# A fourth early slot of experts, uneven weight halves and another order of loads in a decoder block

## The edit

A fourth early slot takes the first 128 tokens of the second expert, again in plain fp32, and the table of slots gives that expert 128 entries fewer for the main slots. The halves of `wraw` are no longer equal: the first holds W1 and W2 (2816 columns), the second W3 (1536 columns), so that the fourth slot's gate and up products need the first half only. The rows of the first main slots (`slot_rows_in(0)`) are issued ahead of the second expert's second half. The loads of the third expert wait for the fourth early slot too. The order of the work in the drain is rewritten on every engine: the splits of the first expert's weights and `slot_table` change places, and two VectorE queue ends get a wait.

```diff
--- before.py
+++ after.py
@@ -20,7 +20,8 @@
 NEG = -1e38
 BIG = 1e18
 EPS = 1e-5
-EARLY = 3
+EARLY = 4
+FIRST = 3
 E = 8
 FH = 352
 KF = 3
@@ -220,24 +221,25 @@
                             wait_prev(eng, s["m_y"], k - 2)
                         eng.wait_ge(wraw_in[half], 16 * nxt + 16)
                     for q in (2 * half, 2 * half + 1):
-                        a = q * WQ
-                        hi = wexp[:, bass.ds(other, 1), 0, a:a + WQ].rearrange("p o n -> p (o n)")
-                        lo = wexp[:, bass.ds(other, 1), 1, a:a + WQ].rearrange("p o n -> p (o n)")
+                        a, b = cut[q], cut[q + 1]
+                        hi = wexp[:, bass.ds(other, 1), 0, a:b].rearrange("p o n -> p (o n)")
+                        lo = wexp[:, bass.ds(other, 1), 1, a:b].rearrange("p o n -> p (o n)")
                         if eng is nc.scalar:
-                            nc.scalar.activation(hi, wraw[:, a:a + WQ], ACT.Copy).then_inc(s["whi_ok"], 1)
+                            nc.scalar.activation(hi, wraw[:, a:b], ACT.Copy).then_inc(s["whi_ok"], 1)
                         elif q % 2 == (eng is nc.gpsimd):
                             eng.wait_ge(s["whi_ok"], 4 * nxt + q + 1)
-                            eng.tensor_tensor(lo, wraw[:, a:a + WQ], hi.bitcast(F32), ALU.subtract).then_inc(wlo_ok[q % 2], 1)
-
-
+                            eng.tensor_tensor(lo, wraw[:, a:b], hi.bitcast(F32), ALU.subtract).then_inc(wlo_ok[q % 2], 1)
+
+
+        cut = (0, W12 // 2, W12, W12 + (WE - W12) // 2, WE)
         turn_of = ((2, 3, 0, 1), (0, 1, 2, 3))
 
         def rest_of(eng, e, q):
             eng.wait_ge(s["whi_ok"], 4 * e + turn_of[e].index(q) + 1)
             if e == 1:
                 eng.wait_ge(s["proj_ps"], B)
-            eng.tensor_tensor(wexp[:, e, 1, q * WQ:(q + 1) * WQ], wraw[:, q * WQ:(q + 1) * WQ],
-                              wexp[:, e, 0, q * WQ:(q + 1) * WQ].bitcast(F32), ALU.subtract).then_inc(wlo_ok[q % 2], 1)
+            eng.tensor_tensor(wexp[:, e, 1, cut[q]:cut[q + 1]], wraw[:, cut[q]:cut[q + 1]],
+                              wexp[:, e, 0, cut[q]:cut[q + 1]].bitcast(F32), ALU.subtract).then_inc(wlo_ok[q % 2], 1)
 
         pos = [5 * D]
 
@@ -286,7 +288,7 @@
                 if e == 0:
                     pool.wait_ge(s["table_in"], 16)
                 if e == 11:
-                    pool.wait_ge(s["first_in"], 16)
+                    pool.wait_ge(s["first_in"], 32)
                 pool.wait_ge(s["dest_ok"], g + 1)
                 pool.wait_ge(s["wt_ok"], 2 * g + 2)
                 for k in range(2):
@@ -381,31 +383,33 @@
                     scatter(k - 3)
                 if M2:
                     split_next(nc.gpsimd, k)
+            split_o(14)
             enter(9)
             y_rows(12)
-            split_o(14)
             enter(10)
             add_ctx(13)
             gather_early(0)
             y_rows(13)
-            add_ctx(14)
             gather_early(1)
             split_o(15)
+            add_ctx(14)
+            y_rows(14)
             gather_early(2)
             enter(11)
-            y_rows(14)
             add_ctx(15)
             enter(12)
+            gather_early(3)
             y_rows(15)
-            scatter_early(0)
             enter(13)
             enter(14)
+            scatter_early(0)
             enter(15)
             scatter_early(1)
             first_gather()
+            second_gather()
             scatter_early(2)
-            second_gather()
             third_gather()
+            scatter_early(3)
             pool.wait_ge(s["x2_out"], 16 * 11)
             pool.wait_ge(s["x2_late"], 16 * (B - 11))
             pool.wait_ge(s["spare_out"], 32)
@@ -442,8 +446,8 @@
 
             def load_half(e, half):
 
-                a = 2 * half * WQ
-                sp.dma_start(wraw[:, a:a + 2 * WQ], w_moe[e][:, a:a + 2 * WQ]).then_inc(wraw_in[half], 16)
+                a, b = cut[2 * half], cut[2 * half + 2]
+                sp.dma_start(wraw[:, a:b], w_moe[e][:, a:b]).then_inc(wraw_in[half], 16)
 
             def load_first():
                 sp.wait_ge(s["qT_ps"], B)
@@ -453,20 +457,23 @@
             def load_expert(e, half):
                 sp.wait_ge(wlo_ok[0], 2 * (e - 1) + half + 1)
                 sp.wait_ge(wlo_ok[1], 2 * (e - 1) + half + 1)
+                if e == 2:
+                    sp.wait_ge(s["m_y" if half else "m_gu"], EARLY)
                 load_half(e, half)
 
             def load_second(half):
                 if half == 0:
-                    sp.wait_ge(s["m_gu"], EARLY)
+                    sp.wait_ge(s["m_gu"], FIRST)
                     sp.wait_ge(wlo_ok[0], 2)
                     sp.wait_ge(wlo_ok[1], 2)
                 else:
-                    sp.wait_ge(s["m_y"], EARLY)
+                    sp.wait_ge(s["m_y"], FIRST)
                 load_half(1, half)
 
             def first_rows():
                 sp.wait_ge(s["entry_out"], 32 * 11)
-                sp.dma_start(first[:], slot_rows[:, 0:EARLY]).then_inc(s["first_in"], 16)
+                sp.dma_start(first[:, 0:FIRST], slot_rows[:, 0:FIRST]).then_inc(s["first_in"], 16)
+                sp.dma_start(first[:, FIRST:], slot_rows[:, 16:16 + EARLY - FIRST]).then_inc(s["first_in"], 16)
 
             def slot_rows_in(e):
 
@@ -478,7 +485,7 @@
                     sp.wait_ge(s["begins_ok"], 1)
                     sp.wait_ge(s["tokens_in"], 16 * e)
                     a = sp.value_load(begins[0:1, e:e + 1], min_val=1, max_val=NS - 1)
-                n = B - EARLY if e < 1 else B
+                n = B - (FIRST, EARLY - FIRST, 0)[min(e, 2)]
                 c = 16 * e + B - n
                 into = tokens[:, 0:n, :] if e == 0 else tokens[:, bass.ds(a, n), :]
                 sp.dma_start(into, slot_rows[:, c:c + n, :]).then_inc(s["tokens_in"], 16)
@@ -512,10 +519,10 @@
             load_first()
             ctx_rows_in(14)
             first_rows()
+            ctx_in(14)
+            ctx_rows_in(15)
             x2_to_out(12)
             x3_to_rows(12)
-            ctx_in(14)
-            ctx_rows_in(15)
             x2_to_out(13)
             x3_to_rows(13)
             ctx_in(15)
@@ -524,8 +531,8 @@
             x2_to_out(15)
             x3_to_rows(15)
             load_second(0)
+            slot_rows_in(0)
             load_second(1)
-            slot_rows_in(0)
             for e in range(1, E):
                 slot_rows_in(e)
             for e in range(2, E):
@@ -762,8 +769,7 @@
                 turn(t0[:], ahead[j]).then_inc(s["m_xT"], 1)
 
             def early_gate_up(j):
-                for half in range(2):
-                    pe.wait_ge(wraw_in[half], 16)
+                pe.wait_ge(wraw_in[0], 16 * (j // FIRST + 1))
                 pe.wait_ge(s["e_x"], j + 1)
                 wait_prev(pe, s["m_h"], j)
                 if j == 0:
@@ -786,6 +792,7 @@
 
             def early_down(j):
                 pe.wait_ge(s["e_h"], j + 1)
+                pe.wait_ge(wraw_in[1], 16 * (j // FIRST + 1))
                 pe.wait_ge(s["o_ok"], B)
                 wait_prev(pe, s["m_yok"], j)
                 for f in range(KF):
@@ -848,48 +855,52 @@
                 moe(EARLY + 1, False, True, False)
 
             score(15)
+            proj_o(14)
+            turn_prob(15, 0)
             turn_y(12)
-            turn_prob(15, 0)
-            proj_o(14)
             turn_prob(15, 1)
             turn_prob(15, 2)
+            turn_kn(14)
             turn_prob(15, 3)
             values_01(15)
             values_at(15, 2)
+            count_picks()
+            values_at(15, 3)
             turn_x3(12)
-            values_at(15, 3)
+            early_x(0)
+            gate(12)
             turn_y(13)
-            gate(12)
-            early_x(0)
-            count_picks()
-            turn_kn(14)
             early_gate_up(0)
             early_x(1)
             proj_o(15)
-            rank(4)
             turn_x3(13)
             early_gate_up(1)
             turn_kn(15)
+            rank(4)
+            gate(13)
             early_turn_h(0)
-            gate(13)
             early_x(2)
-            early_down(0)
             turn_y(14)
             early_gate_up(2)
             turn_x3(14)
-            early_turn_h(1)
             gate(14)
             turn_y(15)
+            early_turn_h(1)
             rank(5)
-            early_down(1)
+            early_x(3)
+            early_down(0)
             turn_x3(15)
             gate(15)
+            early_turn_h(2)
             rank(6)
-            early_turn_h(2)
+            early_down(1)
             totals()
+            early_gate_up(3)
             early_down(2)
             main_x()
+            early_turn_h(3)
             main_gate_up()
+            early_down(3)
             pe.wait_ge(s["tab_set"], 1)
             slots(pe, moe)
 
@@ -1026,7 +1037,7 @@
                 if e == 1:
                     act.wait_ge(s["proj_ps"], B)
                 act.wait_ge(wraw_in[q // 2], 16 * e + 16)
```

(151 more changed lines are left out.)

## The program it belongs to

```python
x = x + attention(layernorm(x))            # 4 tiles' worth of heads, fp32
x = x + wkv(w, u, k=layernorm(x), v=ctx)   # a scan over time
h = layernorm(x)
scores = einsum('btd,ed->bte', h, Wg)      # 16*128 tokens, 8 experts
topk_s, topk_i = top_k(scores, 2)
probs = softmax(topk_s)
for e in range(8):                         # D = 512, FH = 352
    g = silu(h @ W1[e].T) * (h @ W2[e].T)
    y = y + w[..., e:e+1] * (g @ W3[e].T)
x = x + y
```

## The kernel as it stood

| what | value |
|---|---|
| median of the runs | 664.96 us |
| lowest and highest run | 662.93 and 668.65 us |
| the profiled execution's own time | 667.64 us |
| span of the profile | 665.9 us |
| TensorE busy | 601.7 us, 90% |
| VectorE, ScalarE, GpSimd busy | 68%, 56%, 43% |

### One profiled run, no edit

How to read it: one execution, slowest core, us unless ns; L and a number is a source line. 1 busy time by engine, 2 the same in 40 slices (tenths; PEclk the granted TensorE clock), 3 DMA queues, 4 the chain that set the end, 5 groups by cost and what they waited for, 6 DMA issues and landing times.

```text
span 665.9 us, 15276 instructions
## 1 busy us (share of the span) xinstructions
PE 601.7 (90%) x4551; PEld 507.5 (76%) x4552; DVE 452.9 (68%) x948; ACT 375.7 (56%) x858; POOL 287.1 (43%) x274
## 2 busy tenths in 40 slices
PE   3999999999999999999979872899999999999980
PEld 2777788777877778777766532799999999999970
DVE  4676889999899999989997983254444444535330
ACT  4666778787788877887787852142424242424210
POOL 1222233330354413444763453165656574838331
PEclk9999999999999999999988975999999999999996
DMA  8700010111101131111332145565656574744432
GB/s 323 277 2 1 33 64 33 64 50 50 64 33 49 50 131 57 40 49 50 110 102 79 49 120 129 174 150 138 150 142 148 144 204 87 196 95 79 79 50 30
DMA packets 26767, 64.50 MB, mean 97 GB/s; under 512 B 5328, under 2 KB 5328, under 8 KB 24656
## 3 DMA queue, kind: packets, MB, share of 16 engines
q1 hardware_dynamic: 17328, 44.19, 19.3%
q0 software_dynamic: 9392, 19.70, 16.0%
HBM read 45.24 MB, written 18.78 MB: 96 GB/s over the span
## 4 chain that ended last, share of the span: by engine, by line
PE 81%; issue 6%; DMA 5%; DVE 3%; POOL 2%; ACT 2%; POOLq 0%; SPq 0%; DVEq 0%; ACTq 0%
PE qk_ps L542 11%; PE qk_ps L543 11%; PE qk_ps L544 11%; PE t L548 7%; PE att L629 4%; PE vp L542 4%; PE vp L544 4%; PE vp L543 4%; PE att L542 3%; PE att L543 3%; PE att L544 3%; PE att L634 3%; PE att L621 3%; PE qk_ps L548 2%; PE att L640 2%
## 5 line engine op out<-in xcount | busy, mean ns | idle before, releaser
L542 PE MATMUL qk_ps<-wbig,xnT_hi 128*128 (+2 forms) x400 | 146.9, 367 | 11.1 <-issue 5.0
L543 PE MATMUL qk_ps<-wbig,xnT_hi 128*128 (+2 forms) x400 | 140.2, 350 | 0.0
L544 PE MATMUL qk_ps<-wbig,xnT_lo 128*128 (+2 forms) x400 | 140.1, 350 | 0.0
L542 PEld LDWEIGHTS qk_ps<-wbig,xnT_hi 128*128 128x128 f32 x400 | 76.7, 192 | 18.9 <-issue 14.8
L544 PEld LDWEIGHTS qk_ps<-wbig,xnT_lo 128*128 128x128 f32 x400 | 76.7, 192 | 5.9
L543 PEld LDWEIGHTS qk_ps<-wbig,xnT_hi 128*128 128x128 f32 x400 | 76.9, 192 | 4.1
L261 POOL TENSOR_TENSOR yT<-num,rden 128x512 f32<-128x512 f32 x16 | 21.1, 1319 | 126.1 <-issue 112.4
L913 ACT ACTIVATE scratch<-att,nb 128x128 f32<-128x128 f32 x256 | 73.7, 394 | 2.7 <-DVE nb L1304 2.7
L1118 ACT ACTIVATE kA<-qk_ps 128x352 f32<-128x352 f32 x34 | 15.8, 464 | 92.1 <-PE qk_ps L544 92.1
L1625 DVE TENSOR_TENSOR qT<-qk_ps,kA 128x352 f32<-128x352 f32 x34 | 17.9, 525 | 71.5 <-ACT kA L1118 71.5
L369 POOL DMA_INDIRECT y_out<-o_sb,ids_out x34 | 54.7, 1608 | 5.7 <-issue 5.1
(11 more groups left out here) (198 smaller groups left out, 1501.1 us busy)
## 6 DMA issues: line engine op xcount, KB each, us to landing
wraw<-w_moe SPq DMA_DIRECT2D x16, 1088.0 KB, 5.5
vT<-ctxT SPq DMA_DIRECT2D x16, 256.0 KB, 2.7
ctx_rows<-ctx SPq DMA_DIRECT2D x16, 256.0 KB, 3.0
y_out<-xres SPq DMA_DIRECT2D x16, 256.0 KB, 2.1
x3n_rows<-x3n SPq DMA_DIRECT2D x16, 256.0 KB, 2.0
xres<-x SPq DMA_DIRECT2D x2, 1536.0 KB, 13.9
scratch<-w_qkv SPq DMA_DIRECT2D x4, 512.0 KB, 7.4
scratch<-w_qkv SPq DMA_DIRECT2D x1, 1024.0 KB, 10.9
```

What stands on the lines that cost most here:

```text
L542: pe.matmul(dst, hi[:, k, :], w_hi, start=first, stop=False)
L543: pe.matmul(dst, hi[:, k, :], w_lo, start=False, stop=False)
L544: return pe.matmul(dst, lo[:, k, :], w_hi, start=False, stop=last)
```

## Measured

The edit cost 1.9% of the run time.

The changed kernel took 679.33 us (median; 674.75 to 683.78) beside 665.32 us for the kernel before: a ratio of 1.0189, 95% interval 1.0145 to 1.0232. (A ratio here is the figure on record with its interval, which is not exactly the quotient of two medians; that would be 1.0211.) The forecast was 657.5 us. The profiled execution took 674.75 us, with a span of 672.8 us, 6.9 us more than the 665.9 us of before; its executions differ in mean granted clock, 0.972 and 0.973 in the two shorter (676.71 and 674.75 us), 0.957 and 0.959 in the two longer, which were not traced, so the trace shows about half of the 14 us between the medians; where the other half lay in the longer executions stays open.

The account below looks back on a forecast made before the run. The prediction took TensorE to bound the main slots and summed -6.5 +3.2 -4.5 -1 +1.5 = -7.3 us, to about 657.5 us, 8 times in 10 between 652 and 664 us.

Parts of the forecast that it names:

- One main slot fewer: In the main slots: one slot of the second expert goes, which takes off 6.5 us.
- The early slot's products in the gap: TensorE's idle stretch before the first gather: gate and up products fit there; down product and transposes add 3.2 us.
- Slot rows out from behind the weights: Before the first main slot: rows land about 5 us earlier, first main product starts near 408 us, gaining 4.5 us.
- A higher clock at the first main products: At the first main products: the shorter idle leaves the clock higher, an estimated gain of 1 us.
- The 1.5 us set aside for the rest of the reordering: In the reordered drain: 1.5 us added, as every engine has more to do and ScalarE loads tables twice more.
- The strongest way to the other side: At the start: first weight half lands past 400 us, holding the first main slot up 10 us more; then 668 us.

## Afterwards

### Why the prediction was wrong

**The main cause, which the prediction did not have as a term at all.** Loading each expert in halves of 1.44 and 0.79 MB in place of twice 1.1 MB makes the gather of the next slot's token rows late. A gather issued beside a load lands about when the load does: 4.7 to 5.7 us after its issue with 1.1 MB, where the slot left it about 5.7 us, and 6.4 to 7.3 us with 1.44 MB, where the slot leaves it about 5.3 us, as GpSimd's larger share of the split also sends it out later. TensorE waited five times, 7.7 us in all, once for each of the experts 3 to 7, and the slots behind took longer too; in all the loop took 11.3 us more than before in the profiled executions. With equal halves for experts 2 to 7 and all the rest of the change kept, the kernel took 1.0017 times the time of before (0.9994 to 1.0041) in place of 1.0189; with the uneven halves alone in the kernel before it took 1.0222 (1.0165 to 1.0280). So the uneven halves account for the loss against the kernel before. In the traces equal halves bring back about 9 of the 11.3 us; the other 2 us stay in the loop, where load and gather are now issued 0.2 to 0.3 us apart and the gather takes 5.4 to 5.9 us. The forecast took the uneven halves as something for the fourth early slot, counted what the first half's landing costs there, and stopped: it did not ask what the same two sizes do in a loop that loads six more experts with them.

The Trainium skill, page "DMA: Bandwidth & Descriptors", section "Queues, rings and completion order", says that each DMA engine takes turns between its queues packet by packet. By that rule a 256 KB gather is held up by the packets of a bulk load between its own; the traces agree in that it ended with the load or up to 0.8 us behind it (both 7.2 us after their issue with 1.44 MB; 5.4 us beside a load of 5.0 us with 1.1 MB). How the packets interleave no run here shows.

**One main slot fewer: right.** The forecast took 6.5 us off for it; the main slots went from 34 to 33, and an undisturbed one takes 6.71 us. (The two rows that gave 6.5 start at different members of a group of three transposes.)

**The early slot's products in the gap: right.** They were to run from 397 to 402 us and ran from 396.3 to 401.3 us; the third slot's down product, forecast to end near 405 us, ended at 403.9 us; the fourth's down product took 2.74 us behind the first main gate-up, as forecast.

**Slot rows out from behind the weights: right up to the gather, wrong in what it gives.** The rows landed in 1.7 us in place of 6.6, and the first transpose began at 405.17 us, not 409.78. But the first main product was to start near 408 us and started at 411.87 us. VectorE had `second_id` and `third_id` (the ids of the next two slots' tokens) ahead of `low_x` (the low part of the first slot's rows), and they need rows of the second and third expert that stand behind the second weight half in the queue of loads. VectorE waited 5.92 us and then 2.15 us for them, and `low_x`, whose input was there at 406.4 us, ran at 410.94. That weight half in turn waits for the third early slot's down product, and the fourth's gate and up products stand ahead of it on TensorE: it was issued at 403.88 us, where the kernel before had issued both halves and gone on to the rows by 398.39 us. The forecast followed the first slot's rows and not the next ones', nor the order in which VectorE consumes them; the gain of 4.5 us came to 0.6 us. The trace of before could not show this wait; the diff could: it puts the two ids ahead of `low_x`.

**A higher clock at the first main products, 1 us: near.** From the first of them to the end of that group TensorE took 5.5 us (411.87 to 417.35) in place of 6.2 (412.48 to 418.67), so 0.7 us.

**That gain is not to be had by one move.** With `low_x` ahead of the two ids the wait of 5.74 us fell to 1.3 us, and 4.5 us returned as a wait for `slot_table`; with `slot_table` moved up too, 3.4 us returned as a wait for ScalarE, which holds the fourth early slot's result until the scatter of the third one's result releases `o_sb`, the one buffer for both; and that scatter stands behind a gather on GpSimd that waited 8.15 us for `second_id`. So each time it is the late rows of the second and third expert by another way, and no run issued these rows earlier, ahead of the second weight half. With equal halves and both moves the kernel took 0.9977 times the time of before (0.9952 to 1.0002). The forecast gain of 7.3 us is 1.1%; the interval allows 0.5% at the most, less than half of that. The trace of equal halves with `low_x` moved, 0.4 us shorter than the one of before, says where the 6.7 us of the slot that is gone went: 2.45 us into a later start of the main slots (part of it a slower drain in that execution, at a granted clock of 0.67 from 390 to 400 us), 2.75 us into the loop and 1.1 us into the end behind it. The 1.5 us set aside for the rest of the reordering were too small for that.

**The strongest way to the other side named the wrong place.** It had the larger first half of the second expert land after 400 us and hold up the start. That half was in time, as the fourth slot's gate and up products began at 396.3 us; the same size hurt in the loop.

**A wait costs more than itself.** The five waits are 7.7 us, the loop lost 11.3. The slots that end in a wait take another 0.8 us together beyond the wait, and the slot behind it takes 7.02 to 7.04 us in four cases and 8.58 us in one, where 6.71 is undisturbed. Two of them, as start:end, length, busy time of each engine, granted clock, DMA share and GB/s:

```profile
453.42:460.45 7.03, 7.03 (x41) 6.34 (x42) 2.70 (x7) 0.95 (x2) 3.00 (x4) 1.00 0.68 181
482.63:491.21 8.58, 8.58 (x40) 7.89 (x41) 2.70 (x7) 0.95 (x2) 2.99 (x4) 0.80 0.56 141
```

TensorE is busy throughout in both. The first has a full clock, and its extra 0.3 us lies between its transposes and its first products; the second has a granted clock of 0.80. In the changed kernel with `low_x` moved, whose profiled execution took 679.98 us, three of the five slots behind a wait took 8.4 to 8.6 us; this is one way in which executions of the same kernel can differ by several us.

### What to carry to other kernels

When a change resizes a transfer for the sake of one place, list every place that issues it: in a loop, compare the landing time of the latency-bound transfer that flies beside it with the time until its data is needed, here 7.2 us against 5.3. Ask as well what the larger piece does to the work that stands ahead of that transfer, here a split that grew from 2.63 to 3.38 us and sent the gather out 0.5 us later. A slack that the profile shows as no wait at all can be nearly used up: in the kernel before, gathers beside a load took up to 5.7 us of about 5.7. And when a new piece of work is put into a gap, follow each engine's queue through the next two or three units of work: waits that stand in program order ahead of the critical operation pass from one engine to the next as each is removed, for as long as the late input behind them stays late.

### What the runs showed of the hardware that was not expected

A gather of 128 rows of 2 KB, which takes 3.4 us alone, in the loop of experts 3 to 7 ended with the load of weights that was issued just ahead of it or up to 0.8 us behind that load, 4.7 to 7.3 us after its own issue, not after a fixed surcharge.

A wait of 1.6 to 2.0 us inside an otherwise full loop was in some cases followed by several matmuls at half the clock and in others not: from 483.5 to 486.5 us of the changed kernel, at a granted clock of 0.51, their starts lie 0.29 us apart in place of 0.16, which costs another 1.5 us beside the other cases. The two paces fit the levels of 1.2 and 2.4 GHz; the Trainium skill, page "TensorE: Matmul & The Clock Gate", section "Part 1: The HAM clock gate", says that the clock is at one or the other and that recent activity decides which. The trace agrees here: the engine busy ahead of the wait, 1.88 us idle, then the lower pace. Behind a wait of 1.86 us at 453 us the pace stayed full, and why the two differ is not shown.
